# Two down-projection weight pairs moved ahead of the second half of the gate/up chunk 1, in a fused four-layer LoRA kernel

### What does this kernel compute?

```
x = x + down(silu(gate(x)) * up(x))          # L0: 512 -> 1376 -> 512, each of the three with a rank-16 adapter
x = x + adapter1(x)                          # L1: rank 16 only
x = x + x @ W2.T + adapter2(x)               # L2: 512 x 512, rank 32
x = x + x @ W3.T + bias + adapter3(x)        # L3: 512 x 512, rank 16
```

### What was edited?

The load order becomes pieces 0 to 9, 16, 17, 10 to 15, 18 to 27. TensorE multiplies pieces 16 and 17 (the down pairs of chunk 0's activations) after the transpose of chunk 0, ahead of most of pieces 10 to 15, and the lists of ScalarE and VectorE follow that order. The B rows of the gate/up adapter are split in two parts instead of three, the first ahead of the scaling of `t`. The gather of `gu_b` no longer waits for a piece, those of `down_a` and `down_b` wait for pieces 4 and 10 (before: both 8), those of L1 for piece 15 (before: 16). The number of warm-up calls goes from 6 to 11 (12 to 22 matmuls on zeros).

```diff
+LOAD_ORDER = [*range(10), FIRST_DOWN, FIRST_DOWN + 1, *range(10, FIRST_DOWN), *range(FIRST_DOWN + 2, PIECES)]
+LOADED = [LOAD_ORDER.index(n) for n in range(PIECES)]
+EXACT_COUNT = [sum(LOADED[e] <= at for e in EXACT) for at in LOADED]
+SPLIT_COUNT = [LOADED[n] + 1 - EXACT_COUNT[n] for n in range(PIECES)]
...
+            at = slice(0, CHUNK_0[1]) if part == 0 else slice(CHUNK_0[1], FFN)
...
-            for n in range(PIECES):
+            for n in LOAD_ORDER:
...
-            pool.wait_ge(w_landed[1], 16)
             gather("gu_b", gu_b_raw, 2 * RANK)
-            pool.wait_ge(w_landed[8], 16)
+            pool.wait_ge(w_landed[4], 16)
             gather("down_a", down_a_raw)
+            pool.wait_ge(w_landed[10], 16)
             gather("down_b", b_raw["down_b"], ROWS)
-            pool.wait_ge(w_landed[16], 16)
+            pool.wait_ge(w_landed[15], 16)
...
+            gu_b_his(0)
             act.wait_ge(signs_ready, 1)
             t_sign_rows("gu", None)
-            gu_b_his(0)
+            gu_b_his(1)
             pieces_hi(8, 9)
+            lora_cols_hi("down", "down_a")
             silu(0)
-            pieces_hi(10, 11)
-            gu_b_his(1)
-            pieces_hi(12)
+            pieces_hi(16)
             act_hi_part(0)
-            pieces_hi(13)
-            gu_b_his(2)
-            pieces_hi(14, 15)
-            lora_cols_hi("down", "down_a")
+            pieces_hi(17, 10, 11, 12)
+            silu(1)
+            pieces_hi(13, 14)
+            act_hi_part(1)
+            pieces_hi(15, 18)
+            silu(2)
+            b_sign_rows("down_b")
...
+            gu_b_lo_rows(0)
             t_add_rows("gu", None)
-            gu_b_lo_rows(0)
+            gu_b_lo_rows(1)
             pieces_lo(8, 9)
+            lora_cols_lo("down")
             product(0)
-            pieces_lo(10, 11)
-            gu_b_lo_rows(1)
-            pieces_lo(12)
+            pieces_lo(16)
             act_lo_part(0)
...
+            pieces_lo(17, 10, 11, 12)
             product(1)
...
+            pieces_lo(13, 14)
+            act_lo_part(1)
+            pieces_lo(15, 18)
+            product(2)
...
-            keep_warm(6)
+            keep_warm(11)
...
+            gu_high(8)
+            gate_up_lora(0)
+            gu_low(8)
+            gu_high(9)
+            gu_low(9)
+            act_transpose(0)
             down_low(0)
             down_high(16)
+            down_high(17)
             down_lo(16)
+            gu_high(10)
+            down_lo(17)
+            gu_high(11)
+            gu_low(10)
+            gu_high(12)
+            gu_low(11)
+            gate_up_lora(1)
+            gu_high(13)
+            gu_low(12)
+            gu_high(14)
+            gu_low(13)
+            act_transpose(1)
+            gu_high(15)
+            gu_low(14)
+            gu_low(15)
+            gate_up_lora(2)
             down_low(1)
-            down_high(17)
             down_high(18)
+            down_lo(18)
             act_transpose(2)
-            down_lo(17)
             down_high(19)
-            down_lo(18)
             down_lo(19).then_inc(resid_done, 1)
             down_low(2)
```

More of the change, by code:

```diff
@@ L63 @@
 EXACT = (0, 7, 8, 9, FIRST_LATE, FIRST_L2 - 1)
-EXACT_COUNT = [sum(e <= n for e in EXACT) for n in range(PIECES)]
-SPLIT_COUNT = [n + 1 - EXACT_COUNT[n] for n in range(PIECES)]
+LOAD_ORDER = [*range(10), FIRST_DOWN, FIRST_DOWN + 1, *range(10, FIRST_DOWN), *range(FIRST_DOWN + 2, PIECES)]
+LOADED = [LOAD_ORDER.index(n) for n in range(PIECES)]
+EXACT_COUNT = [sum(LOADED[e] <= at for e in EXACT) for at in LOADED]
+SPLIT_COUNT = [LOADED[n] + 1 - EXACT_COUNT[n] for n in range(PIECES)]
 OVER = {FIRST_L2 - 4 + i: (COLS_AT[n], [n]) for i, n in enumerate(CHUNK_PIECES[1])} | \
@@ L280, in cols_views, with gu_b_part @@
             return v[:, :, :, 0:3], v[:, :, :, 3], l3_a_raw[:, :].rearrange("p (k r) -> p k r", k=KT), 3
-        def gu_b_part(copy, c):
-            at = slice(CHUNK_0[c], CHUNK_0[c] + CHUNK_W[c])
+        def gu_b_part(copy, part):
+            at = slice(0, CHUNK_0[1]) if part == 0 else slice(CHUNK_0[1], FFN)
             return gu_b_rows[copy * 2 * RANK:(copy + 1) * 2 * RANK, at], gu_b_raw[:, at]
@@ L460, in _ @@
                 down_a_late_ready, 1)
[L461 to L466, removed]
+            pieces_hi(19)
             act.wait_ge(act_transposed, CHUNKS)
@@ L570, in _ @@
                 signs_ready, 1)
+            gu_b_lo_rows(0)
             t_add_rows("gu", None)
-            gu_b_lo_rows(0)
+            gu_b_lo_rows(1)
             pieces_lo(8, 9)
+            lora_cols_lo("down")
             product(0)
-            pieces_lo(10, 11)
-            gu_b_lo_rows(1)
-            pieces_lo(12)
+            pieces_lo(16)
             act_lo_part(0)
-            pieces_lo(13)
-            gu_b_lo_rows(2)
-            pieces_lo(14, 15)
+            pieces_lo(17, 10, 11, 12)
             product(1)
-            lora_cols_lo("down")
-            pieces_lo(16)
+            pieces_lo(13, 14)
+            act_lo_part(1)
+            pieces_lo(15, 18)
+            product(2)
             b_add_rows("down_b")
[L586 to L589, removed]
+            pieces_lo(19)
+            pieces_lo(22)
             t_add_rows("down", L0_SCALE)
@@ L701, in gate_up_lora @@
                 pe.wait_ge(t_ready, T_DONE["gu"])
-                pe.wait_ge(gu_b_lo, c + 1)
-                pe.wait_ge(gu_b_hi_again, c + 1)
+                pe.wait_ge(gu_b_lo, min(c, 1) + 1)
+                pe.wait_ge(gu_b_hi_again, min(c, 1) + 1)
                 rows = gu_b_rows[0:GU_ROWS, CHUNK_0[c]:CHUNK_0[c] + CHUNK_W[c]]
@@ L778, in _ @@
                    start=(k == 0), stop=True, skip_group_check=True)
[L779 to L799, removed]
             def down_high(n):
```

### What did one profiled run look like?

How to read it: one execution, slowest core, us unless ns; L and a number is a source line. 1 busy time by engine, 2 the same in 40 slices (tenths; PEclk the granted TensorE clock), 3 DMA queues, 4 the chain that set the end, 5 groups by cost and what they waited for, 6 DMA issues and landing times.

```text
span 59.0 us, 777 instructions; the slowest of 8 cores (57.6 to 59.0 us)
## 1 busy us (share of the span) xinstructions
PE 50.6 (86%) x273; PEld 39.8 (67%) x273; DVE 33.2 (56%) x55; ACT 33.7 (57%) x59; POOL 12.2 (21%) x19
## 2 busy tenths in 40 slices
PE   1970099999999999999999999969996999999920
PEld 1950027777764368697786887659956899989910
DVE  3006009665035489999899995077925583942210
ACT  4521048465074899998999743398352909652220
POOL 3004422000066000000662400632873000000000
PEclk9999999999999999999999999999999656999999
DMA  0497999999999999999999999996113000000023
GB/s 0 159 164 121 236 338 328 297 322 300 305 355 345 319 297 263 274 324 350 364 332 337 283 301 335 318 300 251 58 20 103 0 0 0 11 0 0 0 73 105
DMA packets 5235, 12.23 MB, mean 207 GB/s; under 512 B 831, under 2 KB 1231, under 8 KB 5232
## 3 DMA queue, kind: packets, MB, share of 16 engines
q1 hardware_dynamic: 4864, 11.42, 62.2%
q0 software_dynamic: 368, 0.76, 5.2%
HBM read 11.92 MB, written 0.26 MB: 206 GB/s over the span
## 4 chain that ended last, share of the span: by engine, by line
PE 49%; DMA 32%; ACT 5%; DVE 5%; SPq 2%; issue 2%; POOL 1%; POOLq 0%
DMA w_raw<-l_w 23%; PE banks L873 12%; DMA w_raw<-gu 9%; PE banks L664 8%; PE banks L689 7%; PE banks L644 7%; PE banks L815 5%; DVE w_hl L497 4%; ACT w_hl L374 3%; PE banks L653 3%; PE banks L860 2%; PE banks L742 1%; PE banks L834 1%; ACT act_nat L416 1%; PE banks L841 1%
## 5 line engine op out<-in xcount | busy, mean ns | idle before, releaser
L497 DVE TENSOR_TENSOR w_hl<-w_raw,w_hl 128x512 fp32r<-128x512 f32 (+2 forms) x22 | 19.9, 920 | 8.6 <-ACT w_hl L374 8.3
L374 ACT ACTIVATE w_hl<-w_raw 128x512 fp32r<-128x512 f32 (+2 forms) x22 | 17.6, 812 | 7.6 <-DMA w_raw<-gu 5.2
L644 PE MATMUL banks<-w_hl,x_hl 128*128 128x512 f32 (+1 forms) x36 | 10.5, 413 | 0.0
L644 PEld LDWEIGHTS banks<-w_hl,x_hl 128*128 128x128 f32 x36 | 7.0, 213 | 3.9 <-issue 1.7
L664 PE MATMUL banks<-w_raw,x_raw 128*128 128x512 f32 x12 | 6.8, 681 | 3.2 <-DMA w_raw<-gu 3.2
L873 PE MATMUL banks<-w_hl,x_hl 128*128 128x256 f32 x48 | 8.7, 319 | 0.0
L873 PEld LDWEIGHTS banks<-w_hl,x_hl 128*128 128x128 f32 x48 | 7.4, 219 | 0.0
L653 PE MATMUL banks<-w_hl,x_hl 128*128 128x512 f32 (+1 forms) x18 | 5.8, 402 | 0.0
L664 PEld LDWEIGHTS banks<-w_raw,x_raw 128*128 128x128 f32 x12 | 2.3, 209 | 4.5 <-issue 4.4
L341 POOL DMA_INDIRECT l_a_raw<-l_a,index x3 | 2.9, 970 | 11.7 <-DMA w_raw<-down_pairs 11.4
L644 PE MATMUL banks<-w_hl,act_hl 128*128 128x512 f32 x16 | 4.3, 400 | 0.0
(11 more groups left out here) (81 smaller groups left out, 62.0 us busy)
## 6 DMA issues: line engine op xcount, KB each, us to landing
w_raw<-down_pairs SPq DMA_DIRECT2D x5, 512.0 KB, 16.9
w_raw<-gu SPq DMA_DIRECT2D x8, 256.0 KB, 7.2
w_raw<-gu SPq DMA_DIRECT2D x4, 512.0 KB, 10.0
w_raw<-gu SPq DMA_DIRECT2D x4, 352.0 KB, 14.9
w_raw<-l_w SPq DMA_DIRECT2D x4, 256.0 KB, 13.4
w_raw<-l_w SPq DMA_DIRECT2D x2, 512.0 KB, 14.9
x_raw<-x_t SPq DMA_DIRECT2D x1, 256.0 KB, 3.3
l_b_raw<-l_b SPq DMA_DIRECT2D x1, 256.0 KB, 13.9
```

The source lines that it names most:

```text
L374: return nc.scalar.activation(dst, src, ACT.Copy)
L497: return nc.vector.tensor_tensor(dst, src, hi.bitcast(F32), ALU.subtract)
L644: mm(dst, x[rows, part, tile(k)], weights(0, i, cols), stop=True, start=(first and i == 0 and part == 0), skip_group_check=True)
```

### How fast was the old version?

| What | Value |
| --- | --- |
| median of 3 runs | 61.16 us |
| the profiled execution's own time | 61.01 us |
| its span, slowest core | 59.0 us (cores 57.6 to 59.0) |
| PE busy | 50.6 us, 86% |
| DVE busy | 33.2 us, 56% |
| ACT busy | 33.7 us, 57% |
| moved by DMA | 12.23 MB, 207 GB/s over the span |

### What happened to the run time?

Change in run time: +7.5%.

The changed kernel takes 65.69 us (median of 4 runs, 65.49 to 66.31) against 61.19 us for the kernel before (median of 4, 60.56 to 61.48): ratio 1.0749, 95% interval 1.0595 to 1.0902, so 4.5 us slower. In the profiled execution (65.6 us) the cores span 61.6 to 63.8 us, before 57.6 to 59.0.

A forecast was written before the change was run, and what follows sets the result against it. The prediction took the weight stream, through piece 22's landing, split and the copy of L1's input, to set the end. With 0 removed and 0 to 0.3 us added, it forecast 61.1 us, range 60.2 to 62.1.

The forecast's parts named there:

- The stall behind the transpose of chunk 0: TensorE at about 21 us waits for chunk 0's low activations, behind VectorE's 1024-column split and their own: 1.2 to 1.9 us.
- The warm-up gives back up to 1.0 us of it: At the start, the longer warm-up may run the first product, 2.04 us for two matmuls, in half the time.
- The slack of 0.8 us takes the rest: Before L1, TensorE ends its down products at 37.63 us, about 0.8 us before ScalarE starts copying L1's input.
- 0 to 0.3 us added: Net sum on the path to the end: stall less warm-up gain and slack, with 0 removed.
- The landing of piece 22 stays at 37.2 us: This L2 weight piece keeps its place in the stream and ahead of the copy; landing may shift 0.3 us either way.
- The way to the other side: Stall and pieces 10 to 15, landing some 3 us later, push down products 1 us or more past the copy: 62.2 us.

### Why was the prediction wrong?

The forecast was no change, 61.1 us in a range of 60.2 to 62.1; the kernel took 65.69 us, 4.5 us more than before. The main cause is the order of ScalarE's and VectorE's lists: the change put silu of chunk 1 ahead of the splits of gate/up pieces 13 and 14, and the split of chunk 1's activations ahead of piece 15. ScalarE stood idle for 4.70 and 2.04 us in front of those two, though the pieces behind them had landed before it went on, and TensorE then waited 1.37 and 1.36 us for the splits. With only these splits moved ahead again the kernel took 63.06 us, 2.63 us less. The second cause is the wait of 1.51 us between the transpose of chunk 0 and the first down product, which the change put directly behind each other; with piece 10 also multiplied between them the kernel took 61.90 us, a further 1.16 us less.

Point by point:

- **The stall behind the transpose of chunk 0**, estimated at 1.2 to 1.9 us for VectorE's split of one 1024-column piece and its split of the activations: right in place and size, 1.51 us on every core, but only half right in the cause. On core 0 the transposes ended at 23.50 us, and VectorE's split of the piece (23.04 to 24.27 us) ran beside them and beside ScalarE's rounding of the activations (23.53 to 24.13 us), which the forecast left out. The two ended almost together: after the rounding alone VectorE could have gone on at about 24.16 us instead of 24.18 us (an estimate from these rows), so without the piece ahead the wait would be nearly the same. That the size came out is in part luck.
- **The warm-up gives back up to 1.0 us of it**: wrong. The first product did speed up from 2.04 to 1.10 us, but TensorE then waited for the next pieces, so that the start of the gate/up adapter's low products came at 16.26 us on the median core, not earlier than the 15.85 of before. With 6 instead of 11 warm-up calls in the changed kernel that start was at 16.13 us, and the time of 66.27 us was not below the 65.69 us. The forecast had itself said that chunk 0 then waits for its pieces, and still booked the gain against the stall.
- **The slack of 0.8 us takes the rest**: wrong for most cores. The slack is the time between the end of the down products and the copy of L1's input, 37.63 to 38.46 us on core 2, whose profile the forecast was read from. Before the change TensorE waited for that copy for 0.50 us on core 2 and 0.26 us on core 4, and on the other six cores not at all. On core 3, for one, the copy started 0.11 us after TensorE had ended the products it waits for, and TensorE went on without a bracket:

```profile
37.73 0.87 PE L689 MATMUL banks<-act_late,down_a_late 128*64 128x128 f32 x6
37.84 0.60 ACT L374 ACTIVATE x_nat<-banks 128x512 f32<-128x512 f32 x1
38.53 0.66 PE L834 MATMUL banks<-consts_sb,x_nat 128*128 128x128 f32 x4
```

There TensorE, and not the weight stream, already set the time, and any stall of TensorE lengthens it.
- **"0 to 0.3 us added"**: the step that failed. The sum had one stall in it and no term for the waits that the new lists of ScalarE and VectorE make; the runs showed two more, 1.37 and 1.36 us, in front of pieces 13 and 15, and on most cores nothing to set the first against. (The terms named, 1.9 less 1.0 less 0.8 us, come to 0.1 us at most, and not 0.3.) The splits of these pieces were taken as done when TensorE asks for them, since their landing allowed it. An engine's list holds up all that is behind a wait: the Trainium skill, page "TensorE: Matmul & The Clock Gate", section on the array's architecture, calls the queues of ScalarE and VectorE "strict FIFO". The trace agrees, with 4.70 us of idle time in front of silu while the last of the pieces behind it had landed by 29.45 us. Putting only pieces 13 and 14 first took away one of the two waits and left the other at 1.36 us: they add.
- **The landing of piece 22 stays at 37.2 us**: right, 37.7 us on core 0 (35.3 to 37.7 on the eight cores, before 36.5 to 37.6). But it was on the chain that set the end only as long as TensorE was done before it. With TensorE 4.4 us later the copy of L1's input waited for TensorE, at 43.90 us, and the slack at the stream was of no use.
- **The way to the other side**, stall and later pieces pushing the end by 1 us to 62.2 us: right in direction, too small by 3.5 us, and with the wrong second half. Piece 15 did land later (split from 26.98 us on core 2 before; landed by 28.3 to 30.8 us on the eight cores after), but TensorE did not wait for it in the changed kernel.

Open: the last 0.5 us or so between the kernel before and the kernel of 61.90 us (splits of pieces 13 to 15 ahead, piece 10 between the transpose and the down products) is within the interval of their ratio (0.9988 to 1.0269). Its trace has a new wait of up to 1.39 us for the product of chunk 1, behind pieces that land later, on five cores; no run separates it. No run shows a gain from the new load order either: the best kernel with it took 61.90 us, beside 61.32 us for the kernel before. The 0.4 us that the start of the adapter's low products came later is likewise within what its cores differ by (15.24 to 17.52 us).

### What carries over to other kernels?

When loads are reordered, walk the new list of every engine and ask at each wait who releases it, and what the releaser needs next: an operation that waits for TensorE must not stand ahead of a split that TensorE needs right after releasing it, if that split's data is there already. Slack at a join is to be read on every core (here 0.8 us on the profiled one and almost nothing on most), and it covers at most the first stall; count all of them before netting. And an operation moved forward in a list takes its inputs with it: the change moved the split of the down adapter's columns ahead of silu of chunk 0, and with the gather of these columns left as late as it was before, ScalarE waited 3.3 to 4.7 us for it and the kernel took 73.98 us.

### What did the runs show of the hardware?

Gathers of few bytes took long to land while the weight stream filled the DMA engines: the down adapter's rows, 128 rows of 704 bytes, took 6.8 to 8.0 us from issue to landing on the eight cores of the changed kernel, and the down B rows up to 10.1 us. By the fit in the Trainium skill, page "DMA: Bandwidth & Descriptors", section on the anatomy of a DMA on the GpSimd path, 90 KB would be an estimated 2.2 us; the trace does not agree, and the measured 6.8 to 8.0 us, at a DMA share of about 1.00, decide here.

A hole in TensorE's work can cost a second time, through the clock. On core 0 of the changed kernel TensorE idled 2.25 us in chunk 0, waiting for a piece, and its clock then fell (windows: stretch, length, busy PE, PEld, DVE, ACT, POOL, granted clock, DMA share, GB/s):

```profile
8.00:10.20 2.20, 1.86 (x7) 1.16 (x7) 1.90 (x3) 1.24 (x3) 0.00 (x0) 1.00 1.00 284
10.20:12.40 2.20, 0.00 (x0) 0.00 (x0) 0.00 (x0) 0.63 (x1) 0.40 (x1) 1.00 0.96 293
12.40:17.50 5.10, 5.06 (x13) 3.66 (x14) 2.84 (x5) 2.86 (x5) 0.56 (x1) 0.67 1.02 333
```

The mean of 0.67 is made of both levels: 0.50 (1.2 GHz) from 13.6 to 16.0 us and 1.00 (2.4 GHz) again from 16.8 us. At the lower one two matmuls of 512 columns took 0.85 instead of 0.45 us (from the start of one pair to the start of the next), and this core came to the adapter's low products at 17.52 us, the latest of the eight. With core 1, which had shorter waits, no fall of the clock and 17.38 us, it was the slowest pair of the run, so waits alone can cost as much. The three waits of 1.36 to 1.51 us further on, each between stretches of full work, left the clock at 1.00 on all 8 cores from 22 to 40 us.
